# Projections of grouped attention with the weights stationary and 400 tokens streaming

### What is the reference?

```python
def _fp8_linear_pertensor(x, wq, w_scale, in_scale):
    xq = _div_clamp_fp8(x, in_scale)
    return jnp.einsum('bsi,oi->bso', xq * in_scale, wq) * w_scale
...
ln_out = _ln(hidden_states, ln_w, ln_b)
q = _fp8_linear_pertensor(ln_out, wq, wq_scale, q_in_scale).reshape(b, s, g, hpg, d)
q = _ln(q, qln_w, qln_b)
k = _fp8_linear_pertensor(ln_out, wk, wk_scale, k_in_scale).reshape(b, s, g, d)
k = _ln(k, kln_w, kln_b)
v = _fp8_linear_pertensor(ln_out, wv, wv_scale, v_in_scale).reshape(b, s, g, d)
core = _gqa(q, k, v).reshape(b, s, nh * d)
qx = _fp8_linear_pertensor(ln_out, wqx, wqx_scale, qx_in_scale).reshape(b, s, g, hpg, d)
qx = _ln(qx, qxln_w, qxln_b)
kvx = jnp.einsum('bsi,oi->bso', cond, w_kv_x)
kx, vx = jnp.split(kvx, 2, axis=-1)
kx = _ln(kx.reshape(b, sc, g, d), kxln_w, kxln_b)
xout = _gqa(qx, kx, vx.reshape(b, sc, g, d)).reshape(b, s, nh * d)
cat = jnp.concatenate([core, xout], axis=-1)
catq = _div_clamp_fp8(cat, proj_smooth)
return jnp.einsum('bsi,oi->bso', catq, wproj) * (proj_in_scale * proj_w_scale)
```

### What was edited?

For q, k and qx (five heads of 128 features per group) the weights become the stationary operand, as two float32r parts, and the tokens of four sequences, 400 columns, stream. One head for 400 tokens is a unit: eight matmuls, 80 units in all, one or two in a step, and six ahead of the first step. The output has features on partitions, so the heads are not turned. The mean over the features is taken out of the weights (each weight column's mean over the head's 128 outputs is subtracted when the weights are scaled), and the variance is a matmul with a column of 1/128 over the squares, split into two float32r parts, into one row per head. The rows go to DRAM as reciprocals and come back broadcast to all partitions; GpSimd multiplies, and ScalarE applies the norm's weight and bias. The values keep the old form. The quantised tokens of q, k and qx are stored as float32r, which takes the room of the contexts: these are streamed, three slots in the quantising stage and two in the attention, 722 KB for each step.

```diff
+PARTS = 5
+PART_COL = (0, 128, 256, 512, 640)
+PART_IN = ("q_in", "q_in", "k_in", "qx_in", "qx_in")
+PART_XQ = (0, 0, 1, 2, 2)
+V_COL = 384
+CTX_SLOTS = 2
...
+                if i == 2 and b + 3 != B:
+                    sp.wait_ge(S_["edge"], b + 1)
+                    if b + 3 < B:
+                        sp.dma_start(slots[b % 3], a["context"][b + 3]).then_inc(ring_in[b % 3], 16)
+                    else:
+                        sp.dma_start(slots[b % 3], a["context"][b % 3]).then_inc(early_in["first_contexts"][b % 3], 16)
...
+            def mean_of_weights():
+
+                dve.wait_ge(early_in["weights"], 16)
+                dve.reduce_sum(w_sum[:, :, :], w_raw[:, :, :].rearrange("p c (h o) -> p c h o", o=P), AX_X).then_inc(S_["w_sum"], 1)
+                dve.wait_ge(S_["w_sum"], 1)
+                for j in range(PARTS):
+                    h = PART_COL[j] // P
+                    at = PARAM_AT[PART_IN[j]]
+                    last = dve.scalar_tensor_tensor(w_mean[:, :, h], w_sum[:, :, h], -1.0 / P, core.params[:, at:at + C],
+                                                    ALU.mult, ALU.mult)
+                last.then_inc(S_["w_mean"], 1)
...
+        def half_and_part(u):
+
+            return u // PARTS, u % PARTS
+
+        def step_of(u):
+            h, j = half_and_part(u)
+            return 4 * h - 5 + min(j, 3)
+
+        def units_of(n):
+
+            return [u for u in range(UNITS) if step_of(u) == n]
+
+        FIRST = [u for u in range(UNITS) if step_of(u) < 0]
+        FIRST_BANKS = (2, 4, 5, 6, 7, 2)
+
+        def bank_of(u):
+            return FIRST_BANKS[u] if u < len(FIRST) else 2
+
+        def raw_of(u):
+            h, j = half_and_part(u)
+            return raw[:, h % 2, j, :]
...
+            def inverse_rows(m):
+
+                sp.wait_ge(S_["inv_ready"], m + 1)
+                sp.dma_start(std_rows[m], rows[:, (m % 4) * T:(m % 4 + 1) * T]).then_inc(S_["inv_saved"], 16)
+                sp.wait_ge(S_["inv_saved"], 16 * m + 16)
+                if m:
+                    sp.wait_ge(S_["scaled"], m)
+                sp.dma_start(inv[:, :, :], std_rows[m].unsqueeze(0).broadcast_to([P, PARTS, T])).then_inc(S_["inv_in"], 16)
+
+            def step(g, s, b, n):
+                if b == 0:
+                    load(g, s)
+                if n + 1 < G * B:
+                    inverse_rows(n + 1)
+                if n + 2 < G * B:
+                    sp.wait_ge(S_["ctx_mm"], n + 1)
+                    sp.dma_start(ctxT[:, n % 2], a["context"][(n + 2) % B]).then_inc(ctx_in[n % 2], 16)
+                if b == 6 and g + 2 < G:
+                    sp.wait_ge(S_["w_lo"], (g + 1) * PARTS)
+                    sp.wait_ge(S_["v_low"], g + 1)
+                    sp.dma_start(w_raw[:, :, :], a["qa_w"][g + 2]).then_inc(S_["w_in"], 16)
...
-            def project_tokens(g, s, b, n):
-
-                if b == 0 and not early(g, 1):
-                    pe.wait_ge(S_["w_lo"], g * C)
-                if not early(n, 1):
-                    pe.wait_ge(S_["tok_nrm"], n)
-                at = 0
-                for kind, width in enumerate(KIND_COLS):
-                    for part in range(3):
-                        for k in range(C):
-                            mm = pe.matmul(psum[0:T, 2 + at // 512, at % 512:at % 512 + width],
-                                           xq[:, kind, k, b * T:(b + 1) * T], w3[:, s, part, k, at:at + width],
-                                           start=(part == 0 and k == 0), stop=(part == 2 and k == C - 1))
-                    at += width
-                mm.then_inc(S_["tok_mm"], 1)
+            def project_unit(u):
+
+                h, j = half_and_part(u)
+                bank = bank_of(u)
+                if h >= 2:
+                    pe.wait_ge(S_["w_lo"], (h // 2 - 1) * PARTS + j + 1)
+                if u == len(FIRST) - 1:
+                    pe.wait_ge(S_["raw_ready"], 1)
+                elif u >= len(FIRST):
+                    pe.wait_ge(S_["raw_ready"], u)
+                for k in range(C):
+                    for part in range(2):
+                        mm = pe.matmul(psum[:, bank, 0:HALF], two[:, part, j, k, :],
+                                       xqf[:, PART_XQ[j], k, (h % 2) * HALF:(h % 2 + 1) * HALF],
+                                       start=(k == 0 and part == 0), stop=(k == C - 1 and part == 1))
+                mm.then_inc(S_["unit_mm"], 1)
+
+            def variance(u):
+                h, j = half_and_part(u)
+                pe.wait_ge(S_["lo_ready"], u + 1)
+                if j == 0 and h:
+                    pe.wait_ge(S_["rows_std"], h)
+                for part in range(2):
+                    mm = pe.matmul(psum[:, 3, 0:HALF], pick[:, P - 1 - j:2 * P - 1 - j], split[:, u % 2, part, :],
+                                   start=(j == 0 and part == 0), stop=(j == PARTS - 1 and part == 1))
+                mm.then_inc(S_["var_mm"], 1)
+
+            def project_values(g, s, b, n):
+
+                if b == 0 and g:
+                    pe.wait_ge(S_["v_low"], g)
+                if n:
+                    pe.wait_ge(S_["v_out"], n)
+                for part in range(3):
+                    for k in range(C):
+                        mm = pe.matmul(psum[0:T, 1, 256:256 + P], xqv[:, k, b * T:(b + 1) * T], v3[:, s, part, k, :],
+                                       start=(part == 0 and k == 0), stop=(part == 2 and k == C - 1))
+                mm.then_inc(S_["v_mm"], 1)
...
-                pe.wait_ge(S_["tok_nrm"], n + 1)
-                for i in range(5):
-                    mm = pe.transpose(psum[:, 7, i * T:(i + 1) * T], nrm_t[:, i, :], ident[0:T, 0:T])
-                mm.then_inc(S_["tt_mm"], 1)
 
             def scores(n):
-                pe.wait_ge(S_["tt_out"], n + 1)
+                pe.wait_ge(S_["heads_ready"], n + 1)
                 pe.wait_ge(S_["tx_out"], n + 1)
                 if not early(n, 1):
                     pe.wait_ge(S_["o_read"], n)
                 for h in range(2):
-                    pe.matmul(psum[0:T, 6 + h, 0:TC], qT[:, 2 + h, :], kxT[:, :], start=True, stop=True)
-                    mm = pe.matmul(psum[0:T, 6 + h, TC:TC + T], qT[:, h, :], kT[:, :], start=True, stop=True)
+                    pe.matmul(psum[0:T, 6 + h, 0:TC], heads[:, 3 + h, :], kxT[:, :], start=True, stop=True)
+                    mm = pe.matmul(psum[0:T, 6 + h, TC:TC + T], heads[:, h, :], heads[:, 2, :], start=True, stop=True)
...
+                units = units_of(n)
+                project_values(g, s, b, n)
+                for u in units_of(n - 1):
+                    variance(u)
+                for u in units[:-1]:
+                    project_unit(u)
                 if not early(n, 1):
                     scores(n - 1)
                 project_context(g, s, b, n)
+                for u in units[-1:]:
+                    project_unit(u)
...
+            pe.wait_ge(S_["scales"], 3)
+            for u in FIRST:
+                project_unit(u)
+                if u >= 2:
+                    variance(u - 2)
+            variance(FIRST[-2])
...
+            def high_squares(u):
+
+                act.wait_ge(S_["raw_ready"], u + 1)
+                if u >= 2:
+                    act.wait_ge(S_["var_mm"], u - 1)
+                act.activation(split[:, u % 2, 0, :], raw_of(u), ACT.Square).then_inc(S_["hi_ready"], 1)
+
+            def deviations(h):
+
+                act.wait_ge(S_["var_mm"], PARTS * h + PARTS)
+                if h == 0:
+                    act.wait_ge(S_["scales"], 4)
+                if h:
+                    act.wait_ge(S_["inv_saved"], 16 * 4 * h)
+                act.activation(rows, psum[0:PARTS, 3, 0:HALF], ACT.Sqrt, scale=row_scale[:, :],
+                               bias=core.eps[1e-5][0:PARTS]).then_inc(S_["rows_std"], 1)
+
+            def heads_out(n):
+
+                act.wait_ge(S_["scaled"], n + 1)
+                for i, (at, name) in enumerate(((slice(0, 2), "qln_b"), (2, "kln_b"), (slice(3, 5), "qxln_b"))):
+                    last = act.activation(heads[:, at, :], heads[:, at, :], ACT.Identity, scale=head_scale[:, i:i + 1],
+                                          bias=core.param(name))
+                last.then_inc(S_["heads_ready"], 1)
...
-                act.activation(qT[:, 0:2, :], psum[:, 7, 0:2 * T].rearrange("p (h t) -> p h t", t=T), ACT.Identity,
-                               scale=core.param("qln_w"), bias=core.param("qln_b"))
-                act.activation(kT[:, :], psum[:, 7, 2 * T:3 * T], ACT.Identity,
-                               scale=core.param("kln_w"), bias=core.param("kln_b"))
-                act.activation(qT[:, 2:4, :], psum[:, 7, 3 * T:5 * T].rearrange("p (h t) -> p h t", t=T), ACT.Identity,
-                               scale=core.param("qxln_w"), bias=core.param("qxln_b")).then_inc(S_["tt_out"], 1)
...
+            def unit_out(u):
+
+                h, j = half_and_part(u)
```

(106 more changed lines are left out.)

279 lines of the change are left out of this document (182 added, 97 removed).

### What does the profiler show before the change?

How to read it: one execution, slowest core, us unless ns; L and a number is a source line. 1 busy time by engine, 2 the same in 40 slices (tenths; PEclk the granted TensorE clock), 3 DMA queues, 4 the chain that set the end, 5 groups by cost and what they waited for, 6 DMA issues and landing times. The chain is left out here.

```text
span 2167.6 us, 35343 instructions
## 1 busy us (share of the span) xinstructions
PE 2100.4 (97%) x13176; PEld 1660.6 (77%) x13176; DVE 1500.8 (69%) x4041; ACT 1178.3 (54%) x3019; POOL 476.0 (22%) x439
## 2 busy tenths in 40 slices
PE   9998999999999999999998899999999999998998
PEld 5645788888888888888887797656656785665997
DVE  2496768777777777777666865676676757885555
ACT  2163767576766767576655444435535446773332
POOL 1210222222222221212111000253243100122442
PEclk9999999999999999999999999999999999999999
DMA  7023110111111100110100403143231320001300
GB/s 259 8 73 115 37 40 9 40 39 38 40 37 40 37 29 20 40 38 11 57 11 1 168 3 110 54 153 117 81 117 59 147 96 21 2 2 73 146 1 31
DMA packets 44178, 130.08 MB, mean 60 GB/s; under 512 B 6711, under 2 KB 21847, under 8 KB 40039
## 3 DMA queue, kind: packets, MB, share of 16 engines
q1 hardware_dynamic: 32488, 108.32, 13.7%
q10 hardware_dynamic: 9504, 8.50, 1.3%
q0 software_dynamic: 2016, 11.01, 1.3%
HBM read 108.05 MB, written 19.37 MB: 59 GB/s over the span
## 5 line engine op out<-in xcount | busy, mean ns | idle before, releaser
L836 PE MATMUL psum<-la_w_both,context 128*128 128x256 f32 (+1 forms) x1536 | 343.7, 380 | 0.2 <-DMA la_w_both<-in_qa_kv 0.2
L836 PEld LDWEIGHTS psum<-la_w_both,context 128*128 128x128 f32 (+1 forms) x1536 | 277.2, 184 | 45.4 <-DMA la_w_both<-in_qa_kv 0.5
L822 PE MATMUL psum<-qa_w,room 128*100 128x256 bf16 (+1 forms) x3072 | 264.0, 246 | 2.3 <-PEq L60 2.3
L822 PEld LDWEIGHTS psum<-qa_w,room 128*100 128x100 bf16 x3072 | 253.1, 125 | 3.2 <-issue 3.2
L946 ACT ACTIVATE qa_prob<-psum,qa_nm 100x361 f32<-100x361 f32 x128 | 71.9, 562 | 165.6 <-DVE qa_nm L1085 165.5
L1196 POOL TENSOR_TENSOR qa_w<-qa_w_raw,qa_w 128x768 bf16<-128x768 f32 x28 | 46.1, 1645 | 362.7 <-DVE qa_w L1027 362.7
L2742 ACT ACTIVATE it_prob<-psum,it_nm 100x257 f32<-100x257 f32 (+1 forms) x256 | 101.9, 412 | 40.0 <-DVE it_nm L2773 40.0
L1047 DVE BATCH_NORM_STATS2 qa_st<-psum 100x6 f32<-100x128 f32 x320 | 69.6, 284 | 74.1 <-PE psum L822 73.9
L1202 POOL TENSOR_TENSOR qa_o<-la_w_qt,qa_o 128x512 fp32r<-128x512 f32 x32 | 40.6, 1269 | 350.5 <-DVE qa_o L1035 350.5
L1076 DVE TENSOR_SCALAR qa_nrm_t<-psum,qa_mv,qa_sd 100x128 f32<-100x128 f32 x320 | 107.8, 403 | 2.4
L858 PE MATMUL psum<-qa_kxT,qa_qT 128*100 128x361 f32 x256 | 98.8, 468 | 1.3 <-ACT qa_qT L940 1.3
(11 more groups left out here) (376 smaller groups left out, 5062.3 us busy)
## 6 DMA issues: line engine op xcount, KB each, us to landing
qa_w_raw<-in_qa_w SPq DMA_DIRECT2D x8, 1536.0 KB, 6.5
la_gf_raw<-in_gf_w SPq DMA_DIRECT2D x16, 768.0 KB, 4.9
qa_piece<-in_tf_pieces ACTq DMA_DIRECT2D x64, 128.0 KB, 2.1
la_w_qt<-in_qa_o SPq DMA_DIRECT2D x8, 1024.0 KB
context<-in_context SPq DMA_DIRECT2D x8, 722.0 KB, 12.4
gf_ternary<-la_gf_made POOLq DMA_DIRECT2D x7, 768.0 KB
gf_ternary<-keep POOLq DMA_DIRECT2D x7, 768.0 KB
tf_ring<-in_tf_w SPq DMA_DIRECT2D x10, 512.0 KB, 3.5
```

The costliest lines, as they stand in the source:

```text
L822: mm = pe.matmul(psum[0:T, 2 + at // 512, at % 512:at % 512 + width], xq[:, kind, k, b * T:(b + 1) * T], w3[:, s, part, k, at:at + width], ...
L836: mm = pe.matmul(psum[0:rows, i // 2, (i % 2) * 256:(i % 2) * 256 + 256], ctxT[:, k, b * TC + t0:b * TC + t0 + rows], kv_raw[:, s, k, :], ...
```

### How long did it take before?

| | |
|---|---|
| time, median of 3 executions | 2172.48 us (2171.51 to 2521.76) |
| the profiled execution, its span | 2167.6 us |
| PE, busy and share of the span | 2100.4 us, 97% |
| PEld | 1660.6 us, 77% |
| DVE | 1500.8 us, 69% |
| ACT | 1178.3 us, 54% |
| POOL | 476.0 us, 22% |
| DMA queue q1 | 108.32 MB, 13.7% of 16 engines |
| first and last token projection (L822) | 193.8 us, 1165.2 us |

### Did it help?

The edit saved 2.9% of the run time.

| | before | after |
|---|---|---|
| time, median | 2174.83 us (2171.51 to 2521.76, 4 executions) | 2109.99 us (2108.4 to 2114.93, 4 executions) |
| profiled execution, span | 2167.6 us | 2106.6 us |
| ratio | | 0.9707, 95% interval 0.969 to 0.9724 |
| first context product to first one of the last step | 198.2 to 1166.9 us | 211.8 to 1102.6 us |
| one attention step, mean of 48 in the middle | 15.35 us | 14.28 us |

The kernel became faster by 2.9%, 65 us. One execution of the kernel before took 2521.76 us, over 1.5% above its fastest; the ratio leaves it out, and without it the median is 2172.48 us and the gain 62 us. The time lies in the range of the prediction, and the gain is 65 us (62 without that execution) where 80 us had been forecast.

A forecast was written before the change was run, and what follows sets the result against it. The prediction took TensorE to bound the 64 attention steps: -92 us of its work plus 12 us of waits, gaps and weight sums gave -80 us, so 2,092 us, range 2,070 to 2,130 us.

The forecast's parts named there:

- The sum on TensorE: Attention steps: 220 us of token projection and 41 us of head transposes go, 169 us of float32r matmuls come, -92 us.
- the price of a matmul with 400 columns: New projections and variances: 0.211 us each, from the output projection's 54.0 us for 256; 800 matmuls, 169 us.
- The waits: TensorE before the scores: 0.7 us of values and 0.4 us of variance ahead instead of 4.1; 3 us allowed over all steps.
- the turned keys of ScalarE: Before the scores: ScalarE writes these while less TensorE work stands in front; 3 us allowed over all steps.
- new work on GpSimd: Attention steps: squares' operations and one multiplication add about 3.6 us of a 14 us step, so GpSimd stays below TensorE.
- The prediction's other point: VectorE in the attention: loses statistics and normalising, gains a copy per unit and the centring of weights; no size given.
- the gaps at the start of the attention: First six units, their squares and the rows' first round trip through DRAM: gaps of about 7 us.
- 2 us for the quantising stage: Stage before the attention, filled by VectorE: about 2 us more for the weight sums.
- The strongest way to the other side: Heads and contexts late: row trip behind a 722 KB context, 2.5 us wait per step, 160 us, kernel about 2,250 us.

### Why was the prediction right, and by how much it missed?

**The cause of the gain.** The kernel went from 2174.83 to 2109.99 us because TensorE has 1.67 us less to do in each of 64 attention steps, 107 us in all, and TensorE bounds them; new waits of TensorE, 0.64 us a step, took 41 us of it back. By the two traces, over steps 8 to 55, and with each group of matmuls counted from the end of the group before it to its own end, a step shows this: the token projection cost 3.96 us, and the value projection that stays costs 0.67, so 3.29 us are gone; the five transposes that turned the heads, with the idle time before them, were 0.72 us; the new projections of q, k and qx, with the weights stationary, cost 1.83 us and the variances 0.51 us. That is -3.29 - 0.72 + 1.83 + 0.51 = -1.67 us. When the two new waits were cut out of the changed kernel, TensorE was busy for 200 of 200 us, the step was 13.63 us, 1.72 us under the kernel before, and the kernel took 2073.7 us. This shows that the work of TensorE is what sets a step once nothing waits.

**The sum on TensorE: right, and too small.** The prediction took 220 us of token projection and 41 us of head transposes away and added 169 us of float32r matmuls, -92 us in all. The same three terms measured 211, 46 and 150 us, so -107 us. The largest error is the price of a matmul with 400 columns: the prediction had 0.211 us, the busy time of eight of the output projection divided by eight. Such a group's busy time holds the tail of its last matmul, in which the next group already starts. In a row with their neighbours the new projections took 0.183 us each (1.83 us for 10 a step), and the output projection 0.185. The same tail stood in the 220 us.

**The waits: the step that missed.** The prediction allowed 3 us in all steps for new waits of TensorE. They are 0.64 us a step, 41 us: a step took 14.28 us, and 13.63 us with the two causes cut out. These were:

- VectorE centres and scales the next group's weights just before it reads the attention output from PSUM, and the scores need those banks. Before, 4 us of token projection stood ahead of the scores; now 0.7 us of values and one variance do, so there is less to cover VectorE's work (this part is read from the programs' order). With that work on VectorE cut to a sliver the wait went and the kernel took 2092.3 us, 18 us less. The prediction saw that the cover shrank, but set against it only the turned keys of ScalarE, and those fitted.
- GpSimd's new work on the squares holds small operations of VectorE. One on 3 columns took 783 ns instead of 222, and stood in front of the copies that TensorE waits for before the values product. With GpSimd's squares cut to a sliver the kernel took 2093.0 us, 17 us less, though half of the 0.33 us wait per step only moved to the scores; some 2 us of the 17 lie behind the last step, where TensorE's clock did not fall in this run and fell in the changed kernel. With VectorE's copies put in front of the small operation, as the kernel before had them, and nothing left out, it took 2096.5 us. So two things of the change make this wait together: GpSimd's squares, and the new order on VectorE, which put the small operation ahead of the copies.

The prediction counted 3.6 us a step of new work on GpSimd and found GpSimd under TensorE. That was right of GpSimd and said nothing of whom it holds up. The prediction's other point, that VectorE loses statistics and normalising, brought little: VectorE's busy time went from 11.5 to 11.3 us of a step, and 1.1 us of these 11.3 are two small operations being held (783 ns instead of 222, and 689 instead of 170).

The Trainium skill, "SBUF — State Buffer", section "Who interferes with whom", says that VectorE and GpSimd share one pair of SBUF ports as an exclusive lock, taken for a whole instruction, by VectorE when it has two SBUF inputs (against a GpSimd operation that reads SBUF) or runs in a two-port mode. By that rule, the trace agrees: the operation on 3 columns, with two SBUF inputs, started 0.04 us after GpSimd's and ended 0.02 us after it, while copies out of PSUM beside the same GpSimd operation took 0.37 and 0.36 us, against 0.35 us otherwise.

**How much of the hit was luck.** The two misses have opposite signs: TensorE's work fell by 15 us more than forecast, and the waits cost 38 us more. With the forecast's own -92 us and 9 us for the two stages' starts, but the measured 41 us of waits, the sum would be -42 us and the time about 2,130 us, the edge of the range.

**The rest of the sum.** The prediction set 7 us for the gaps at the start of the attention, where six heads are projected ahead of the first step, and 2 us for the quantising stage. The latter ended 3.8 us later. From the first matmul of the attention stage to that of the next stage it was 1014.4 us and is 948.2 us, 66.2 us less, where 64 steps at 1.08 us make 69 us; so the start and the end together cost about 3 us. That is a balance: the first context product came 14.2 us after the stage's first matmul where it had come after 4.4 us (TensorE then has six of the projections behind it), and the last group, with no next weights to make, has shorter steps. What makes up the 3.8 us of the quantising stage was not tried; its trace shows TensorE waiting 2.0 us for ScalarE's reads of the projected values, which it did not before, and 3.4 us at the lower clock.

**The strongest way to the other side**, by the prediction, was that the streamed contexts, and the norms' reciprocals on their trip through DRAM (the rows), come late in every step. With the streaming of contexts in the attention steps left out the kernel took 2108.4 us and the step did not move. Streaming is not on the path. The trip of the rows held GpSimd (53.6 us of idle time over all steps in front of the heads' multiplication) and not TensorE: with only VectorE's work on the next weights cut, and the trip in place, the scores waited 1.0 us in all. The trip was not cut out by itself.

**Does TensorE's work turn into time one to one?** Not quite, in the old order either. With one of three weight parts of q, k and qx left out of the kernel before, 1.10 us of TensorE's work went and the step fell by 0.84 us; the rest became a wait for VectorE. In the changed kernel 1.72 us could be had (15.35 - 13.63), and 1.08 us became time.

### What carries over to other kernels?

Where work is taken off the bounding engine, list what its time was covering, in the order of the other engines' programs, and lay each of these chains against the cover that is left; a busy share of 75% says nothing of it. Work that is given to GpSimd has to be priced twice, once for GpSimd and once for VectorE's operations that read SBUF while it runs, and a short one of these that others wait for belongs behind the copies from PSUM or away from GpSimd's long ones. A price per matmul is taken from a row of neighbours in the steady state, not from the busy time of a small group divided by its count.

### What did the runs show of the hardware?

- An operation of VectorE on 3 or 4 columns of SBUF lasted until GpSimd's running operation was over: 0.83 us instead of 0.22, and 0.79 instead of 0.17, each ending 0.02 us after GpSimd's. The one on 3 columns did so in 59 of 64 steps; the one on 4 columns took up to 1.23 us. The profile books this as busy time of VectorE, and not as a wait.
- In the kernel before, GpSimd's operations of 1.3 and 1.6 us did the same to an operation on 400 columns with one SBUF input: it took 1088 ns on average, 368 where GpSimd was idle, and ended 0.22 us after GpSimd's. In the changed kernel it met one in 11 of 64 steps only, and took 437 ns on average.
- A reciprocal over 5 partitions and 100 columns took 758 ns, 7.6 ns a column. One over 128 partitions and 200 columns took 1397 ns, 7.0 ns a column, so the idle partitions saved nothing.
- 722 KB a step into SBUF beside all engines (112 GB/s between 600 and 800 us, 60 with the contexts not streamed, and 33 in the kernel before) changed the step by less than 0.01 us.
- In the changed kernel the granted clock fell to the lower level of 1.2 GHz for 3.4 us at 197.5 us and at 221.4 us, at the start of the attention stage, where TensorE had been idle for 2.9 and 2.7 us. The windows of the kernel after (columns as above, the clock third from the end):

```profile
190.00:200.00 10.00, 7.09 (x18) 3.17 (x17) 0.77 (x8) 1.18 (x2) 0.00 (x0) 0.87 0.51 150
220.00:230.00 10.00, 8.69 (x44) 7.39 (x45) 6.89 (x22) 8.29 (x21) 2.28 (x4) 0.83 0.86 295
```

  The same windows of the kernel before, where TensorE was idle for 2.3 us ahead of the stage and the clock stayed:

```profile
190.00:200.00 10.00, 7.44 (x60) 5.72 (x59) 2.19 (x17) 1.10 (x3) 0.00 (x0) 1.00 0.55 199
220.00:230.00 10.00, 9.09 (x77) 8.07 (x78) 9.05 (x31) 8.00 (x19) 3.53 (x3) 1.00 0.05 15
```

  The length of the idle time does not sort these cases by itself: at 101.9 us the changed kernel's clock fell for 3.4 us after 2.35 us of idle time, and in the kernel before it stayed after as much at the same place, and after 3.3 us at 207.0 us. In the first stretch the projections' matmuls started 0.33 us apart, and 0.18 us apart behind it, so the two stretches account for up to about 3 us of the start.
- At the end of the stage the clock of the changed kernel was at the lower level for another 6.8 us at 1122.5 us and 3.4 us at 1143.0 us, and that of the kernel before was not. From the first context product of the last step to the next stage's first matmul it was 43.2 us in the changed kernel, and 41.0 us in both runs with GpSimd's squares cut, whose clock did not fall there.
